# A graph network kernel: the exponent stage's guard moved into VectorE's multiply, and message gathers written out with direct index columns

## The diff under test

In the exponent stage ScalarE's Relu goes away: Exp gets the bias itself (with the other sign), and the bound that Relu gave is now a minimum with 1, in the same VectorE instruction that multiplies by K. All five multiplies of a round are VectorE's, and GpSimd takes no part. In the message loop the copy of four index columns into a small tile, and the semaphores around it, go away: the loop is written out as 440 gathers that each name their column of SRC, and each waits for its own slot.

```diff
-            with pool.Fori(0, MSG_ROUNDS) as r:
-                for half in range(2):
-                    k = r * MSG_SLOTS + half * HALF
-
-                    pool.wait_ge(sig("msg_used"), k + HALF)
-                    pool.tensor_copy(index[:, half * HALF:(half + 1) * HALF], SRC[:, bass.ds(k, HALF)])\
-                        .then_inc(sig("index_copied"), 1)
-
-                    pool.wait_ge(sig("index_copied"), r * 2 + (half + 1))
-                    pool.sem_inc(sig("index_seen"), 1)
-                    for n in range(half * HALF, (half + 1) * HALF):
-                        gather(MG[:, n, :], p_d, index[:, n:n + 1], gathered[n])
+            for k in range(STEPS):
+
+                pool.wait_ge(sig("msg_used"), k + 1)
+                gather(MG[:, k % MSG_SLOTS, :], p_d, SRC[:, k:k + 1], gathered[k % MSG_SLOTS])
...
-                for g in range(GROUPS):
-                    with pool.Fori(0, GROUPS) as q:
-                        for i in POOL_SLOTS:
-                            pool.wait_ge(sig("exp_ready"), q * GROUP + (u * W * GROUPS + g * W + i + 1))
-                            nc.gpsimd.tensor_tensor(zs[0:P, i, :], zs[0:P, i, :],
-                                                    K[0:P, bass.ds(q * GROUP + i, 1), g * GC:(g + 1) * GC]
-                                                    .rearrange("p a d -> p (a d)"), ALU.mult).then_inc(sig("pool_z_ready"), 1)
...
-                    nc.scalar.activation(zs[0:P, c, :], zs[0:P, c, :], ACT.Relu, bias=cols[0:P, 10, bass.ds(b, 1)])\
-                        .then_inc(sig("held"), 1)
-                    act.wait_ge(sig("held"), q * GROUP + (u * W * GROUPS + g * W + c + 1))
-                    nc.scalar.activation(zs[0:P, c, :], zs[0:P, c, :], ACT.Exp, scale=-1.0).then_inc(sig("exp_ready"), 1)
+                    nc.scalar.activation(zs[0:P, c, :], zs[0:P, c, :], ACT.Exp, scale=-1.0,
+                                         bias=cols[0:P, 10, bass.ds(b, 1)]).then_inc(sig("exp_ready"), 1)
...
-                link(v_.tensor_scalar_mul(c(10), c(0), -SLOPE))
+                link(v_.tensor_scalar_mul(c(10), c(0), SLOPE))
...
-                    if i not in POOL_SLOTS:
-                        dve.wait_ge(sig("exp_ready"), q * GROUP + (u * W * GROUPS + g * W + i + 1))
-                        v_.tensor_tensor(zs[0:P, i, :], zs[0:P, i, :],
-                                         K[0:P, bass.ds(q * GROUP + i, 1), g * GC:(g + 1) * GC].rearrange("p a d -> p (a d)"),
-                                         ALU.mult).then_inc(sig("z_ready"), 1)
+                    dve.wait_ge(sig("exp_ready"), q * GROUP + (u * W * GROUPS + g * W + i + 1))
+                    v_.scalar_tensor_tensor(zs[0:P, i, :], zs[0:P, i, :], 1.0,
+                                            K[0:P, bass.ds(q * GROUP + i, 1), g * GC:(g + 1) * GC].rearrange("p a d -> p (a d)"),
+                                            ALU.min, ALU.mult).then_inc(sig("z_ready"), 1)
```

More of the change, by code:

```diff
@@ L41 @@
 MAX_PARTS = ((0, 1600), (1600, N))
-POOL_SLOTS = (0,)
 GROUP = 5
@@ L1368, in chunk @@
                 def chunk(g, b, i, first, b_round=0):
-                    by_pool = i in POOL_SLOTS
-                    slots = [x for x in range(GROUP) if (x in POOL_SLOTS) == by_pool]
                     q = 0 if isinstance(b, int) else b_round
-                    pe.wait_ge(sig("pool_z_ready" if by_pool else "z_ready"),
-                               q * len(slots) + ((u * GROUPS + g) * GROUPS * len(slots) + slots.index(i) + 1))
+                    pe.wait_ge(sig("z_ready"), q * GROUP + (u * W * GROUPS + g * W + i + 1))
                     rows = xw[0:P, b, :] if isinstance(b, int) else xw[0:P, bass.ds(b, 1), :].rearrange("p a d -> p (a d)")
```

## What the kernel has to compute

```python
# L1: one row per edge, then a maximum over each destination's edges
msg = relu(concat([h[src], h[dst], w[:, None]], 1) @ W1 + b1) @ W2 + b2
agg = segment_max(msg, dst, n)
# L2: attention
xw = (x @ W).reshape(n, heads, out_ch)
alpha = leaky_relu(a_src[src] + a_dst[dst], 0.2)
ex = exp(alpha - segment_max(alpha, dst)[dst])
coef = ex / (segment_sum(ex, dst)[dst] + 1e-16)
out = segment_sum(coef[:, :, None] * xw[src], dst)
```

## Baseline

| What | Value |
| --- | --- |
| median time, 3 runs | 3449.99 us |
| profiled execution | 3453.56 us, its span 3451.8 us |
| busy, share of span | PE 57%, DVE 71%, ACT 41%, POOL 38% |
| granted TensorE clock, mean | 0.804 |
| message loop, 1500 to 1600 us | PE 82.7, DVE 67.6, ACT 34.9, POOL 70.3 us busy, clock 1.00 |
| exponent stage, 2600 to 2700 us | PE 83.1, DVE 99.8, ACT 88.2, POOL 19.7 us busy, clock 0.95 |
| TensorE's idle time in the first message layer (L1293) for gathered rows | 69.5 us |
| ScalarE Relu of the exponent stage (L679) | 302.2 us busy, 375 times |

### Profiler output for the unedited kernel

One profiled execution on the slowest core, in us unless ns is written; L12 is line 12 of the kernel. 1 busy time (PEld: TensorE's weight loads), 2 busy tenths in 40 slices (PEclk: granted clock), 3 DMA queues, 4 the chain that ended last, 5 costly groups with the idle time before them and its releaser, 6 DMA issues.

```text
span 3451.8 us, 57757 instructions
## 1 busy us (share of the span) xinstructions
PE 1981.8 (57%) x11848; PEld 1603.5 (46%) x11849; DVE 2446.8 (71%) x5674; ACT 1427.9 (41%) x3083; POOL 1313.7 (38%) x1102
## 2 busy tenths in 40 slices
PE   0355565555555138888888730587068611882978
PEld 0233444434443126666666620476057511772867
DVE  7777777777777245666666569699979777997333
ACT  0355555555555113333333320587068611882111
POOL 5267766676666106667767300111011100110000
PEclk9977777677666568999999965799579855996989
DMA  6145445554445934454555260001000200003001
GB/s 169 32 83 91 88 83 84 87 90 84 86 81 90 180 88 127 135 135 137 135 134 137 73 158 0 24 25 26 0 27 23 46 0 15 23 15 60 0 1 37
DMA packets 231553, 251.40 MB, mean 73 GB/s; under 512 B 24850, under 2 KB 167318, under 8 KB 230004
## 3 DMA queue, kind: packets, MB, share of 16 engines
q1 hardware_dynamic: 136756, 183.00, 19.5%
q0 software_dynamic: 78688, 59.77, 12.9%
q10 hardware_dynamic: 16060, 8.00, 0.9%
HBM read 189.53 MB, written 61.15 MB: 73 GB/s over the span
## 4 chain that ended last, share of the span: by engine, by line
issue 18%; DVE 15%; PE 13%; POOL 7%; DMA 5%; ACT 2%; DVEq 1%; POOLq 0%; SPq 0%; ACTq 0%; PEldq 0%
POOL U L476 7%; PE PS L1407 5%; DVE U L1050 5%; DVE U L1057 4%; DMA U<-p_d,index 4%; PE PS L1378 3%; PE PS L1293 1%; DVE U L1028 1%; PE PS L1221 1%; ACT U L679 1%; PE PS L1362 1%; DVE U L1070 1%; PE PS L1302 0%; PE PS L1212 0%; PE PS L1294 0%
## 5 line engine op out<-in xcount | busy, mean ns | idle before, releaser
L501 POOL DMA_INDIRECT sum_d<-U,index x440 | 700.8, 1593 | 354.4 <-ACT U L586 207.6
L1378 PE MATMUL PS<-U 125*125 (+1 forms) x3750 | 513.5, 290 | 149.8 <-POOL U L527 77.0
L1378 PEld LDWEIGHTS PS<-U 125*125 125x125 f32 x3750 | 458.4, 196 | 205.1 <-issue 171.0
L1263 PE MATMUL PS<-wts,U 128*125 128x500 f16 x572 | 308.6, 540 | 355.6 <-DVE U L851 349.9
L476 POOL DMA_INDIRECT U<-p_d,index x440 | 426.2, 969 | 192.1 <-issue 101.0
L594 ACT ACTIVATE U<-PS 125x500 f16<-125x500 f32 x572 | 337.2, 590 | 390.4 <-PE PS L1263 370.4
L527 POOL TENSOR_TENSOR U<-U,K 125x625 f32<-125x625 f32 x75 | 116.2, 1549 | 856.9 <-ACT U L682 478.1
L1050 DVE SCALAR_TENSOR_TENSOR U<-U 125x625 f32<-125x625 f32 x375 | 388.6, 1051 | 44.0 <-PE PS L1378 24.7
L679 ACT ACTIVATE U<-U 125x625 f32<-125x625 f32 x375 | 302.2, 806 | 77.8 <-DVE U L1050 77.7
L850 DVE TENSOR_SCALAR wts<-keys,U 128x500 f16<-128x500 f16 x572 | 242.3, 424 | 112.6 <-issue 112.1
L859 DVE TENSOR_TENSOR K<-K,U 125x500 f16 x572 | 235.5, 412 | 121.5 <-ACT U L594 117.4
(11 more groups left out here) (190 smaller groups left out, 3588.3 us busy)
## 6 DMA issues: line engine op xcount, KB each, us to landing
U<-dl_d SPq DMA_DIRECT2D x88, 320.0 KB, 3.7
U<-src_d SPq DMA_DIRECT2D x88, 320.0 KB, 4.5
K<-dl_d SPq DMA_DIRECT2D x110, 256.0 KB
K<-pen_d SPq DMA_DIRECT2D x110, 256.0 KB
U<-rows_d SPq DMA_DIRECT2D x15, 625.0 KB, 3.9
sum_d<-U,index POOLq DMA_INDIRECT x440, 3.4
U<-p_d,index POOLq DMA_INDIRECT x440, 3.0
k_d<-K SPq DMA_DIRECT2D x5, 1400.0 KB
```

What stands on the lines that cost most here:

```text
L501: pool.indirect_dma_start(sum_d[t], bass.IndirectOffsetOnAxis(ap=index[:, n:n + 1], axis=0), rows[:, t, :], None, compute_op=ALU.add).then ...
L1263: mmul(PS[0:P, 4 + j % 2, 0:W * Q], slohot[:, j % 2, 0:P], khot[:, j % 2, :], start=True, stop=True)\
L1378: last = mmul(PS[0:P, 3 + w, 0:D + 1], zs[0:P, i, w * P:(w + 1) * P], rows, start=first, stop=False, skip_group_check=True)
```

## Measured

Faster: a run takes 4.0% less time than it did.

The changed kernel takes 3311.97 us (median of 4 runs, 3309.18 to 3313.22) against 3451.39 us before (4 runs, 3446.93 to 3453.83): 139.4 us less, a ratio of 0.9598 (95% interval 0.9584 to 0.9612).

The account below looks back on a forecast made before the run. The prediction took GpSimd to pace the message loop, with TensorE next, and VectorE to fill the exponent stage. Its terms gave 3450 - 75 (message loop) - 8 (exponent stage) = 3367 us, range 3338 to 3410.

Parts of the forecast that it names:

- the exponent stage at 8 us: Exponent stage: VectorE is full; with all five multiplies its round takes 7.80 us instead of 7.91, 8 us less over 75.
- The fear of a dearer multiply: Exponent stage: a multiply might cost more than 0.78 us, each 0.05 us adding 19 us over 375 chunks; a smaller miss.
- The Relu pass: Exponent stage: the ScalarE pass that goes away, 302 us busy, is off the path and gives nothing by itself.
- Message loop: Message gathers: 1.27 us each instead of 1.46 saves 84 us; TensorE can surely give about 69.5; 75 us taken.
- The rival, slow straight-line gathers: Message loop: direct-column gathers start 1.54 us apart, 35 us more, about 3477 us; little weight, chance of slower overall 0.07.

## Looking back

### Why the time fell by 139 us and not by 83

**The main cause is GpSimd, twice.** In the message loop GpSimd set the pace, and each half of four gathers began with an index copy whose end it waited for: with only the gathers written out, each taking its index column directly, the kernel took 3356.93 us, 87.0 us less. In the exponent stage GpSimd's share of the multiplies held VectorE up: with all multiplies on VectorE and nothing else changed it took 3397.84 us, 46.1 us less. Dropping ScalarE's Relu pass alone gave 5.0 us. The three add up to 138.1 us, against 139.4 measured.

**The step that failed most: the exponent stage at 8 us.** The prediction priced it as 75 equal rounds, each 0.11 us shorter, from one round in mid-stage. From first minimum to last division the three heads became 50.6 us shorter. Three things were in it.

*The round: about 24 us.* The prediction found two minima beside GpSimd's multiply at 2.77 us against 1.56, and expected a round of 10 x 0.78 = 7.80 us instead of 7.91. The mechanism was right, the size not. It took the 0.78 us from a minimum's start to a multiply's start for both instructions. From a multiply's start to the next minimum's it was 0.72 us already in the trace of before:

```profile
2308.93 0.80 DVE L1057 TENSOR_TENSOR U<-U,K 125x625 f32<-125x625 f32 x1
2309.65 0.86 DVE L1050 SCALAR_TENSOR_TENSOR U<-U 125x625 f32<-125x625 f32 x1
```

It stayed so in the new form, and a round is 5 x 1.50 = 7.50 us. Half the pair was read, and the other half assumed. By this alone the term would have been 75 x 0.41 = 31 us, which is too much: the round read was one of the longer ones. A head goes through five groups of five rounds, and the groups behind the first lost 18.7 us in the three heads, 0.31 us a round. The first groups lost some 5 us beyond the delay that comes next (25.7 us with all multiplies on VectorE, 20.6 with that delay alone removed). The fear of a dearer multiply was empty: its median is 803 ns with the minimum and 798 ns without.

*Each head's start: about 20 us, not seen.* At the start of each head the first GpSimd multiply came 7.1 to 7.8 us after its exp, though GpSimd was idle, and in the second head VectorE stood 7.17 us for a free buffer. With a one-column GpSimd multiply added right after each head's all-reduce, the kernel of before took 3424.33 us, 19.6 us less. The trace had pointed there: of TensorE's idle time in this stage 77.0 us is put down to GpSimd's multiply, and 53 of them are three waits, one at the start of each head.

*The Relu pass: about 6 us, put at nothing.* The prediction held it to be off the path. Behind the first group of each head it did give nothing: those groups took 489.6 us with it and without it while GpSimd kept its multiply, and 471.0 us either way without GpSimd. In the first groups it was on the path. In the first head ScalarE loads a table for 1.28 us in each round of that group, and with the Relu pass kept it cannot hide it: without GpSimd's multiply the group took 47.7 us with the Relu pass and 43.0 without. Alone, the edit was worth 5.0 us, and on top of VectorE's multiplies the three heads became 6.2 us shorter.

**Message loop: right mechanism, size 12 us too low.** The prediction found 84 us from the gaps (1.46 against 1.27 us per gather) and then took 75, because TensorE's idle time for gathered rows, 69.5 us, was read as what TensorE could give back. That reading failed, and the gaps' figure was right: 85.7 us by the gathers' first and last starts. Within the loop that idle time fell from 68.1 to 12.6 us, 55.5 us less. TensorE's busy time, for as many matmuls (3297 and 3298 records), fell as well, from 528.6 to 496.3 us, 32.3 us less, at a granted clock of 0.98 and 0.99. So its busy time was no floor; why it shrank was not shown. That the cause is the hand-over is shown: with the loop written out and the copy kept nothing changed (-0.2 us), and with the copy only issued a half earlier 71.4 us went.

The rival, slow straight-line gathers at 1.54 us each, was wrong: 440 of them kept to 1.12 us at most. That the start's slow ones come from the transfers beside them was not tested.

### What to carry to other kernels

On an engine that sets the pace, look for a wait on its own last instruction: issuing the same small copy one half (four gathers) earlier gave 71 of the 87 us, and needing no copy the rest. Take the cost of a repeated pair from the start of one pair to the next, never from half of it, and look at a stage's first pass as well as at one in the middle: here the first group of each head held 31.9 of the 50.6 us. Do not take another engine's busy time for a floor. A share of elementwise work given to GpSimd is to be charged with what it costs VectorE beside it.

### What the runs showed of the hardware

- VectorE's minimum of two tiles and GpSimd's multiply of two tiles did not run side by side:

```profile
2607.59 1.46 POOL L527 TENSOR_TENSOR U<-U,K 125x625 f32<-125x625 f32 x1 [5.67 <-ACT U L682]
2607.73 1.98 DVE L1050 SCALAR_TENSOR_TENSOR U<-U 125x625 f32<-125x625 f32 x1
```

  The minimum took 1.98 us instead of 0.86; without GpSimd in the stage the longest of 375 minima took 0.87 us. Moving one multiply of 0.72 us to VectorE therefore made a round of 7.91 us 0.41 us shorter. The Trainium skill, SBUF — State Buffer, section "SBUF: two separate sides", says that the two engines' shared pair of ports is "an exclusive lock, not a bandwidth split" for a VectorE operation with two SBUF inputs and a GpSimd operation that reads SBUF. This trace agrees that one holds the other up, with the 1.12 us that the minimum lost; 1.32 us of GpSimd's multiply were left when it started. Which of the two waits did not follow the recorded starts: with the Relu pass out, a GpSimd multiply that began 0.29 us before VectorE's took 2.33 us, and VectorE's its usual 0.80; GpSimd's recorded spans are rough.
- The first GpSimd multiply after a partition all-reduce started 7.06 us after its input was ready, and with a one-column multiply in between the chunk's started 0.18 us after it: 19.6 us in three heads. The Trainium skill, GPSIMD Engine Reference, section "2.1 Instruction dispatch", tells of about 6 us for the first call of a freshly loaded kernel, with no instruction of its own in the profile; our delay is of that size. That it is code loading was not shown here, only that an earlier multiply takes it over.
- A GpSimd copy of 128 x 4 indices took 0.19 us, but GpSimd's own next gather, which waited for it, started only 0.79 us after its end; where the wait was for an older copy the gap was 0.16 us.
- ScalarE's 0.80 and 0.72 us passes kept up with VectorE at 1.50 us a chunk, with the Relu pass still in. They did not where a table load of 1.28 us came once a round, in the first group of the first head: 8.64 to 8.75 us a round instead of 7.50. The loads came five times in every run, with the Relu pass and without it; why they came in that group alone was not shown.
